# Scan stages with one operand tile in three segments, a backward scan in place, decay pieces first and a ring of two bank pairs

## The edit

`rows` and `b_diag` have one buffer instead of two, and a tile is loaded in three segments of 16 steps, dt and u/b apart; each segment waits for the fills that last read it. The dt rows move to partition 64, so that a fill reads only the partitions it uses. The c rows get a semaphore of their own and are loaded first. The ring has two pairs of banks. In row and col the six decay fills come first and the six drive fills after them (seq keeps them in turn); the forward scan writes the one tile `ahead`, and the backward scan writes over `drive`. ScalarE's first drive piece of a step then waits until the backward reduction of two half-tiles ago has read that tile, and the wait of the backward scan for the reduction before it is gone.

```diff
@@ -44,7 +44,9 @@
 
 B_COPIES = ((0, 3, 0), (3, 2, 1), (5, 1, 2))
 NCOMBO = sum(n for _, n, _ in B_COPIES)
-ROW_DT = NCOMBO * SEQ
+ROW_U = NCOMBO * SEQ
+ROW_DT = 64
+ROWS_DT = slice(ROW_DT, ROW_DT + PARTS * SEQ)
 ROWS = 128
 REC = 2 * DI + NS
 RECORD = PARTS * REC + NCOMBO * NS
@@ -438,8 +440,15 @@
     DIRS = 1 if carried else 2
     GROUP = 8
     FILLS = 2 * (STEPS // GROUP)
-    RING = 3
+    RING = 2
     SETS = STEPS // 16
+    SEG = STEPS // 3
+
+    def piece(n):
+
+        if carried:
+            return n % 2 == 0, n // 2
+        return n < FILLS // 2, n % (FILLS // 2)
 
     spread_f = sb("spread_f", [ROWS, 128])
     spread = sb("spread", [ROWS, 128], BF16)
@@ -452,7 +461,7 @@
         inputs = [sb(f"inputs{i}", [128, DI, SLOTS]) for i in range(2)]
     else:
         drive = [sb(f"drive{i}", [128, HD, SLOTS]) for i in range(2)]
-        state = [sb(f"state{i}", [128, HD, SLOTS]) for i in range(2)]
+        ahead = sb("ahead", [128, HD, SLOTS])
     y_sb = [[sb(f"y_sb{i}_{d}", [128, SETS, DI]) for d in range(DIRS)] for i in range(2)]
     if carried:
         neg_a = sb("neg_a", [128, DI])
@@ -466,7 +475,9 @@
     c_loaded = sem("c_loaded")
     zeroed = sem("zeroed")
     a_ready = sem("a_ready")
-    loaded = [sem(f"loaded{i}") for i in range(2)]
+    c_loads = [sem(f"c_loads{i}") for i in range(2)]
+    dt_loads = [sem(f"dt_loads{i}") for i in range(3)]
+    u_loads = [sem(f"u_loads{i}") for i in range(3)]
     filled = sem("filled")
     decay_out = sem("decay_out")
     drive_out = sem("drive_out")
@@ -477,7 +488,8 @@
     summed = [sem(f"summed{d}") for d in range(2)]
     y_copied = [sem(f"y_copied{d}") for d in range(2)]
     y_stored = [sem(f"y_stored{i}") for i in range(2)]
-    LOADS = NCOMBO + PARTS + SEQ + 1
+    DT_LOADS = PARTS
+    U_LOADS = NCOMBO + SEQ
     PER = STEPS // GROUP
     ZEROED = 5
 
@@ -519,16 +531,34 @@
                 i, k, b = at
                 if since(i, 2):
                     sp.wait_ge(c_built, i - 1)
-                    sp.wait_ge(filled, FILLS * (2 * i - 2))
-                par, done = k % 2, loaded[k % 2]
-                for q, n_q, _ in B_COPIES:
-                    for part in range(n_q):
-                        sp.dma_start(rows[par][(q + part) * SEQ:(q + part + 1) * SEQ], u_view(b, k, part, DI)).then_inc(done, 16)
-                for part in range(PARTS):
-                    sp.dma_start(rows[par][ROW_DT + part * SEQ:ROW_DT + (part + 1) * SEQ], u_view(b, k, part, 0)).then_inc(done, 16)
-                for s_ in range(SEQ):
-                    sp.dma_start(b_diag[par][s_:ROW_DT:SEQ, :, s_ * NS:(s_ + 1) * NS], b_view(b, k, s_)).then_inc(done, 16)
-                sp.dma_start(c_raw[par][:], c_view(b, k)).then_inc(done, 16)
+                sp.dma_start(c_raw[k % 2][:], c_view(b, k)).then_inc(c_loads[k % 2], 16)
+
+                def dt_segment(g):
+                    ts = slice(g * SEG, (g + 1) * SEG)
+                    if since(i, 1):
+                        sp.wait_ge(filled, FILLS * (2 * i - 1) + (4 * g + 4 if carried else 2 * g + 2))
+                    for part in range(PARTS):
+                        sp.dma_start(rows[ROW_DT + part * SEQ:ROW_DT + (part + 1) * SEQ, ts], u_view(b, k, part, 0)[:, ts]).then_inc(dt_loads[g], 16)
+
+                def u_segment(g):
+                    ts = slice(g * SEG, (g + 1) * SEG)
+                    if since(i, 1):
+                        sp.wait_ge(filled, FILLS * (2 * i - 1) + (4 * g + 4 if carried else FILLS // 2 + 2 * g + 2))
+                    for q, n_q, _ in B_COPIES:
+                        for part in range(n_q):
+                            sp.dma_start(rows[(q + part) * SEQ:(q + part + 1) * SEQ, ts], u_view(b, k, part, DI)[:, ts]).then_inc(u_loads[g], 16)
+                    for s_ in range(SEQ):
+                        sp.dma_start(b_diag[s_:ROW_U:SEQ, ts, s_ * NS:(s_ + 1) * NS], b_view(b, k, s_)[:, ts]).then_inc(u_loads[g], 16)
+
+                if carried:
+                    for g in range(3):
+                        dt_segment(g)
+                        u_segment(g)
+                else:
+                    for g in range(3):
+                        dt_segment(g)
+                    for g in range(3):
+                        u_segment(g)
             if at := s.at(3):
                 i, k, b = at
                 for d in range(DIRS):
@@ -546,7 +576,7 @@
 
         def step(s):
             i, k, trip = s.at(0)
-            pool.wait_ge(loaded[k], 16 * LOADS * (trip + 1))
+            pool.wait_ge(c_loads[k], 16 * (trip + 1))
             if since(i, 2):
                 for d in range(DIRS):
                     pool.wait_ge(summed[d], i - 1 if carried else 2 * i - 2)
@@ -563,24 +593,33 @@
         pe.wait_ge(a_ready, 1)
         pe.wait_ge(zeroed, ZEROED)
 
-        def fill(q, h, par, n):
+        def fill(q, i, h, n):
 
             bank = p_fill[n % RING]
-            t0 = (n // 2) * GROUP
+            is_decay, group = piece(n)
+            t0 = group * GROUP
             ch = slice(h * HD, (h + 1) * HD)
-
-            if since(q, 1) or n >= RING:
-                out = decay_out if (n - RING) % 2 == 0 else drive_out
-                pe.wait_ge(out, PER * q + (n - RING) // 2 + 1)
-            if n % 2 == 0:
+            if h == 0 and t0 % SEG == 0:
+                g = t0 // SEG
+                if is_decay:
+                    pe.wait_ge(dt_loads[g], 16 * DT_LOADS * (i + 1))
+                else:
+                    pe.wait_ge(u_loads[g], 16 * U_LOADS * (i + 1))
+            if n >= RING:
+                was_decay, was = piece(n - RING)
+                pe.wait_ge(decay_out if was_decay else drive_out, PER * q + was + 1)
+            elif since(q, 1):
+                was_decay, was = piece(n - RING + FILLS)
+                pe.wait_ge(decay_out if was_decay else drive_out, PER * (q - 1) + was + 1)
+            if is_decay:
                 for half in range(2):
                     ts = slice(t0 + half * GROUP // 2, t0 + (half + 1) * GROUP // 2)
-                    mm = pe.matmul(bank[:, half, 0:HD * GROUP // 2].rearrange("p (t c) -> p t c", c=HD), spread[:], rows[par][:, ts, ch], start=True, stop=True)
+                    mm = pe.matmul(bank[:, half, 0:HD * GROUP // 2].rearrange("p (t c) -> p t c", c=HD), spread[ROWS_DT, :], rows[ROWS_DT, ts, ch], start=True, stop=True)
             else:
                 for t in range(GROUP):
                     half, col = divmod(t, GROUP // 2)
-                    mm = pe.matmul(bank[:, half, col * HD:(col + 1) * HD], b_diag[par][:, t0 + t, :],
-                                   rows[par][:, t0 + t, ch], start=True, stop=True)
+                    mm = pe.matmul(bank[:, half, col * HD:(col + 1) * HD], b_diag[0:ROW_U, t0 + t, :],
+                                   rows[0:ROW_U, t0 + t, ch], start=True, stop=True)
             mm.then_inc(filled, 1)
 
         def reduce(q, h, par, d, one):
@@ -592,8 +631,9 @@
             for j in range(4):
                 for col in range(4):
                     t = 16 * one + 4 * col + j
+                    state = ahead if d == 0 else drive[h]
                     mm = pe.matmul(p_y[d][32 * col:32 * col + 32, one * HD:(one + 1) * HD],
-                                   c_diag[par][:, t, :], state[d][:, :, 1 + t], start=(j == 0), stop=(j == 3))
+                                   c_diag[par][:, t, :], state[:, :, 1 + t], start=(j == 0), stop=(j == 3))
             if one == SETS - 1:
                 mm.then_inc(summed[d], 1)
 
@@ -621,11 +661,9 @@
             if cur:
                 q, place, trip = cur
                 h, par = place % 2, place // 2
-                if h == 0:
-                    pe.wait_ge(loaded[par], 16 * LOADS * (trip + 1))
             for n in range(FILLS):
                 if cur:
-                    fill(q, h, par, n)
+                    fill(q, 2 * trip + par, h, n)
                 if carried and fwd and fwd[1] % 2 == 1 and n % (FILLS // SETS) == FILLS // SETS - 1:
                     reduce_tile(2 * fwd[2] + fwd[1] // 2, fwd[1] // 2, n // (FILLS // SETS))
                 if n % 2 == 1 and not carried:
@@ -650,7 +688,7 @@
             return bank[:, :, 0:HD * GROUP // 2].rearrange("p g (t c) -> p c g t", c=HD)
 
         def place_of(tile, n):
-            t0 = 1 + (n // 2) * GROUP
+            t0 = 1 + piece(n)[1] * GROUP
             return tile[:, :, t0:t0 + GROUP].rearrange("p c (g t) -> p c g t", g=2)
 
         def copy_y_tile(i, par):
@@ -675,16 +713,19 @@
                     act.wait_ge(summed[0], 2 * trip + place // 2 - 1)
             for n in range(FILLS):
                 if cur:
-                    if n % 2 == 0 and not carried:
+                    is_decay, group = piece(n)
+                    if is_decay and not carried:
                         act.wait_ge(filled, FILLS * q + n + 1)
                         act.activation(place_of(decay[h], n), pieces(p_fill[n % RING]), ACT.Exp,
```

(27 more changed lines are left out.)

## The program it belongs to

```python
# first layer, for xs the rows and then the columns: 384 sequences of 48 steps
A_bar = exp(dt[:, :, None] * A)
h = A_bar * h + dt[:, :, None] * B[:, None, :] * x[:, :, None]   # step by step, 16 states a channel
y = einsum('bdn,bn->bd', h, C)
y1 = scan(xs, reverse=False); y2 = scan(xs, reverse=True)
...
# second layer: one sequence of 2304 tokens per image, forward only, the state carried throughout
deltaA  = exp(delta[..., None] * A)
deltaBu = (delta * u)[..., None] * B[:, :, None, :]
h = deltaA * h + deltaBu
y = einsum('bds,bs->bd', h, C)
```

## The kernel as it stood

| | before |
|---|---|
| median of 3 runs | 8407.14 us |
| profiled execution, its time | 8404.64 us |
| profiled execution, its span | 8402.8 us |
| VectorE busy | 7352.0 us (87%) |
| TensorE busy | 5892.6 us (70%) |
| GpSimd busy | 4597.2 us (55%) |
| ScalarE busy | 4455.5 us (53%) |
| granted TensorE clock, mean | 0.791 |
| DMA queue 1, share of 16 engines | 39.2% |
| row scans, first and last start | 904.7 and 2834.4 us |
| col scans, first and last start | 2895.2 and 4827.9 us |
| seq scalings, first and last start | 6424.5 and 7919.6 us |
| y store in row and col, median issue to landing | 2.4 us |

### Profiler output for the unedited kernel

The page is one execution under the profiler, slowest core; times in us unless marked ns, Lnnn a source line. Parts: engine busy times, 40 slices in busy tenths (PEclk is TensorE's granted clock), DMA queues, the critical chain, the costliest instruction groups (busy, mean ns, idle before and its releaser), DMA issues. The chain is left out here.

```text
span 8402.8 us, 167778 instructions
## 1 busy us (share of the span) xinstructions
PE 5892.6 (70%) x64808; PEld 3631.1 (43%) x64808; DVE 7352.0 (87%) x4089; ACT 4455.5 (53%) x6051; POOL 4597.2 (55%) x2228
## 2 busy tenths in 40 slices
PE   5666577777777577777777789976664666666687
PEld 2333355555555455555555545533332333333343
DVE  9999799999999799999999922269996999999855
ACT  5666455555555455555555411135554666666565
POOL 8888688777777488787787600038883000000001
PEclk7555788888888788888888899975556777787788
DMA  2233434334434334444334255522224554555344
GB/s 68 85 92 87 54 51 54 51 50 53 52 52 51 43 50 52 52 53 53 50 52 52 42 152 145 146 74 84 90 84 71 55 56 55 54 56 55 60 115 98
DMA packets 1178643, 577.57 MB, mean 69 GB/s; under 512 B 949260, under 2 KB 1108120, under 8 KB 1175704
## 3 DMA queue, kind: packets, MB, share of 16 engines
q1 hardware_dynamic: 1178008, 568.29, 39.2%
HBM read 355.76 MB, written 212.34 MB: 68 GB/s over the span
## 5 line engine op out<-in xcount | busy, mean ns | idle before, releaser
L770 DVE TENSOR_TENSOR_SCAN col_state<-col_decay,col_drive 128x4704 f32<-128x4704 f32 x192 | 1913.8, 10041 | 64.6 <-ACT col_drive L685 35.8
L770 DVE TENSOR_TENSOR_SCAN row_state<-row_decay,row_drive 128x4704 f32<-128x4704 f32 x192 | 1913.7, 10039 | 62.8 <-ACT row_drive L685 36.8
L554 POOL TENSOR_TENSOR c_diag<-col_c_raw,col_mask 128x96 f32<-128x96 f32 x192 | 1529.2, 7994 | 464.3 <-PE col_p_y L595 352.6
L554 POOL TENSOR_TENSOR c_diag<-row_c_raw,row_mask 128x96 f32<-128x96 f32 x192 | 1497.4, 7829 | 453.5 <-PE row_p_y L595 375.0
L383 DVE SCALAR_TENSOR_TENSOR p_acc<-p_xpad,p_conv_w,p_acc 96x384 f32<-96x384 f32 x1536 | 1320.7, 930 | 0.0
L595 PE MATMUL col_p_y<-col_state,c_diag 128*32 128x96 f32 x18432 | 923.9, 353 | 452.3 <-DVE col_state L770 279.0
L595 PE MATMUL row_p_y<-row_state,c_diag 128*32 128x96 f32 x18432 | 913.3, 353 | 387.0 <-DVE row_state L770 265.5
L680 ACT ACTIVATE col_decay<-col_p_fill,col_neg_a 128x768 f32<-128x768 f32 x576 | 559.5, 971 | 912.8 <-PE col_p_fill L578 658.5
L680 ACT ACTIVATE row_decay<-row_p_fill,row_neg_a 128x768 f32<-128x768 f32 x576 | 559.2, 971 | 836.3 <-PE row_p_fill L578 571.3
L746 DVE TENSOR_TENSOR_SCAN seq_inputs<-seq_decay,seq_inputs 128x1568 f32<-128x1568 f32 x288 | 984.3, 3418 | 3.2
L595 PEld LDWEIGHTS col_p_y<-col_state,c_diag 128*32 128x32 f32 x18432 | 635.1, 131 | 583.3 <-DVE col_state L770 287.3
(11 more groups left out here) (124 smaller groups left out, 9713.3 us busy)
## 6 DMA issues: line engine op xcount, KB each, us to landing
rows<-rec_dram SPq DMA_DIRECT2D x1296, 144.0 KB
rec_dram<-p_rec SPq DMA_DIRECT2D x288, 324.0 KB, 3.2
xact_dram<-p_xact SPq DMA_DIRECT2D x96, 288.0 KB, 3.3
y_dram<-row_y_sb SPq DMA_DIRECT2D x96, 288.0 KB, 2.4
y_dram<-col_y_sb SPq DMA_DIRECT2D x96, 288.0 KB, 2.4
merge_y_in<-y_dram SPq DMA_DIRECT2D x96, 288.0 KB
merge_y_in<-y_dram SPq DMA_DIRECT2D x576, 48.0 KB
b_diag<-rec_dram SPq DMA_DIRECT2D x1152, 9.0 KB
```

What stands on the lines that cost most here:

```text
L554: c = pool.tensor_tensor(c_diag[k][:, j::4, j * SEQ:(j + 1) * SEQ], c_raw[k][:, j::4].unsqueeze(2).broadcast_to([128, STEPS // 4, SEQ]), m ...
L770: dve.tensor_tensor_scan(flat(state[d][:])[:, way], flat(decay[h][:])[:, way], flat(drive[h][:])[:, way], 0.0, ALU.mult, ALU.add).then_inc ...
```

## Expected

The prediction took VectorE to bound all three scan stages. From 8407 us it added 80 us net for row and col and 335 us for seq, the ring's wait included: 8822 us, range 8610 to 9020.

## Timing with the edit

New time over old: 1.1909, so slower.

The changed kernel takes 10011.58 us (median of 4 runs, 10003.12 to 10019.08) against 8405.85 us before (median of 4): the ratio is 1.1909, with a 95% interval of 1.1888 to 1.1930. It is 1,606 us slower; the prediction said 8822 us, at most 9020.

A forecast was written before the change was run, and what follows sets the result against it.

The forecast's parts named there:

- What bounds the stages: All three scan stages: VectorE bounds them; in row and col its scans run nearly back to back, so little to gain.
- The in-place backward scan, 25 us a stage: Row and col: the backward scan no longer waits for the previous backward reduction, worth perhaps 25 us a stage.
- Row and col, 80 us net: Row and col: y store queued behind the last u segment loses 1 to 2 us per 96 tiles; net +80 us.
- Seq, 335 us: Seq: with one operand tile, loading stops overlapping; cycle 37.6 to 39.5 us against 31.4, 300 to 390 us, +335 taken.
- 9 us to the next release: Seq: from segment 2's landing to the next fill 3, about 9 us of scalings, exposed fills and one scan.
- The ring of two, 202 us in seq: Seq: second scaling of each pair can't be filled ahead; 0.70 us for 288 pairs, 202 us, included in the +335.
- The range: Whole kernel: 8610 to 9020 us, the low end being the ring's wait alone.
- a slower queue and longer y waits: Whole kernel: the case given for the range's high end, 9020 us.

## Review

### Why the prediction was wrong

**The main cause.** The kernel went from 8405.85 to 10011.58 us because SyncE, which issues all loads one after the other, needs a time for each transfer that does not shrink with it, and cutting the loads into three segments made 51 transfers a tile out of 17. The prediction (8822 us, 8610 to 9020) took a tile's issue in seq from before the change, 26.2 us, with at most 2 us more for the smaller transfers, and put the lateness of the y store that is queued behind the loads at 1 to 2 us. These two sizes are the steps that failed: the issue took 34.4 us, and each wait for the store 16.7 us. A `b_diag` transfer holds SyncE 0.73 us whether it carries 9 or 3 KB, about 0.92 us with what lies between two of them; 24 instead of 8 cost some 15 us more a tile. In a single operand tile these stand on the path: the u segments may only start once the old tile has been read. With `b_diag` loaded whole again into two buffers, 8 transfers a tile, the kernel took 8591.38 us; with two buffers but still 24 transfers, 10008.07 us; with one buffer and 8 whole transfers, row and col took 1961.6 and 1963.9 us against 2477 in the changed kernel. So in row and col it is the number of transfers, not of buffers. In seq both count, as `b_diag` in one buffer can only be loaded between the last fill of one tile and the first of the next: it takes 2063.0 us in the changed kernel, 2064.8 with the second buffer alone, 2155.5 with the fewer transfers alone, and 1736.0 with both.

**What bounds the stages: right for the kernel before.** The prediction said that VectorE bounds all three. Its busy time moved only from 7352.0 to 7365.1 us, so that what was lost is idle time before its scans and scalings: it grew by 534, 532 and 538 us in row, col and seq. In the changed kernel the loads and the store bound these stages, not VectorE.

**The in-place backward scan, 25 us a stage: the size fits, but no run shows it alone.** The prediction gave row and col this much for the wait for a reduction that goes. In the changed kernel it can't be seen. With `b_diag` whole in two buffers and three pairs of banks, row and col are 23 and 21 us shorter than before, and row's wait for a reduction falls from 25.9 to 0.2 us. That kernel also has the decay pieces first and the rows in segments, so the gain can't be put down to the scan alone. The whole takes 8374.97 us, 0.9957 times before.

**Row and col, 80 us net: the mechanism right, the size wrong by more than ten times.** The prediction said that the y store, now queued behind the last u segment, would make ScalarE late, for 1 to 2 us on each of 96 tiles. The wait is there, 45 times in row (us in all, times, longest; the waits of ScalarE in the changed kernel, then with `b_diag` whole in two buffers):

```profile
ACT row_y_sb L702 <- DMA y_dram<-row_y_sb: 753.0, 45, 20.2
```

```profile
ACT row_y_sb L706 <- DMA y_dram<-row_y_sb: 182.5, 41, 7.1
```

In the changed kernel it is 16.7 us each time, of which 12.5 us reach VectorE (561.4 us in 45 waits): the stages lost 537 and 535 us. At 4.5 us a time, as with `b_diag` whole in two buffers (182.5 us in 41 waits), the wait is hidden behind the 20 us of scanning. With the y store issued first the kernel took 9123.53 us, so 888 us of the loss ran through this wait. The step that failed is the size of the issue ahead of the store: from the first u segment to the end of the store SyncE issued for 32 us in one tile of row (3014.67 to 3046.72). With `b_diag` whole in two buffers, 8 transfers instead of 24, the same stretch took 16.1 us in one tile and 18.7 us in another, and VectorE waited for a reduction for 14.7 us in the whole row stage.

**Seq, 335 us: the chain right, its largest term wrong.** The prediction built a cycle for a tile out of one tile's issue (26.2 us), its landing (2.4) and 9 us to the next release, and gave the smaller transfers 2 us more. One tile in the trace has 34.4 us of issue and 10.1 us for the landing and the release together, where 11.4 were said. So the issue alone is too small, by 6 to 8 us, on each of 48 tiles: 300 to 390 us, and the shorter landing and release gave back 60 of them. Seq lost 229 us more than said (564 against 335). The 26.2 us were read off whole transfers and taken as a time for a quantity of data. Part of them was waiting, as the issue of the u rows shows (min/median/max ns, before the change):

```profile
L526 SPq DMA_DIRECT2D rows<-rec_dram x864: 277/712/3923, 866.3 to 7862.4; - x173
```

The shortest is 277 ns for a whole transfer, and after the change the median is 278 ns for a third of the data. Eight whole `b_diag` transfers took 11.89 us in the prediction's tile, and 7.3 to 7.8 us in the kernel that loads `b_diag` whole into two buffers. What SyncE waited for before isn't shown. Without that waiting there is left a time for each transfer, and that tripled. The Trainium skill, "DMA: Bandwidth & Descriptors", section "Anatomy of one DMA — SWDGE (gpsimd) path", says of transfers issued from GpSimd that their fixed cost is "dominated by **completion latency**, not setup latency". These loads are issued from SyncE, and here the issue weighed more: from the end of a segment's last issue to the first matmul that waited for it passed 1.4 us (8516.77 to 8518.19), while the segment's 17 issues took 11.1 us.

**The ring of two, 202 us in seq: right as a cost, and hidden as foreseen.** The prediction priced a second decay fill that two pairs of banks leave exposed before every second scaling, and counted it as part of the load cycle. With `b_diag` whole in two buffers a third pair of banks takes the kernel from 8591.38 to 8374.97 us, 216 us, 188 of them in seq. The exposed fill is seen in the changed kernel, 0.53 us from the matmuls' start to the scaling:

```profile
8504.53 0.49 PE L617 MATMUL seq_p_fill<-rows,seq_spread 24*128 24x384 bf16 x2 [0.43 <-DVE seq_decay L768]
...
8505.06 0.96 DVE L768 TENSOR_TENSOR seq_decay<-seq_p_fill,seq_neg_a 128x768 f32<-128x768 f32 x1 [0.59 <-PE seq_p_fill L617]
```

In the changed kernel a third pair gives seq only 29 us, since the loads set the cycle. It brings row and col 44 and 42 us, which was not expected.

One thing of seq stays open. TensorE's mean granted clock in the middle of seq, as a share of full speed, was 0.79 before the change, 0.64 in the changed kernel, 0.65 with `b_diag` whole in two buffers and 0.70 with three pairs of banks as well; the median decay matmul of a fill took 336, 495, 494 and 470 ns. No run parts this from the loads and the ring, so how much of the 188 us, and of the 49 us by which seq stays longer than before in the last of these, is slower fills is not shown.

**The range.** Its high end, 9020 us, allowed for "a slower queue and longer y waits", but both come from the number of transfers and grew together.

### What to carry to other kernels

Count the transfers on an issuing queue, not the bytes: read the shortest issue time of each kind from the trace, add what lies between two issues (0.92 us from one `b_diag` issue to the next here, for 0.73 us each), multiply by the new number of transfers, and put the sum beside the stretch in which they may be issued. A median far above the shortest (712 against 277 ns here) has waiting in it and tells nothing of a smaller transfer. When a load is cut into pieces and its buffer becomes single, look at what else stands in the same queue behind it: here a small store, 0.86 us of issue for two, turned 15 us more of issue ahead of it into a wait of the engine that frees the fills. A cost that is hidden behind another (the ring's 188 us in seq) is found by a run that takes the larger one away first.

### What the runs showed of the hardware

- The issue of a `b_diag` transfer (6 partitions of pieces of 32 bytes) took 0.727 us at 3 KB and 0.728 us at 9 KB, that of a `rows` transfer (8 partitions, 48 KB) 0.28 us. The larger transfer is the cheaper to issue. Why is not settled. The Trainium skill, "DMA: Bandwidth & Descriptors", section "Why a DMA increments its semaphore by 16 and not by 1", says that a transfer runs on the largest number of engines, up to 16, that divides the slowest dimension of both its sides, and that the issuing sequencer itself writes the part of the semaphore that the unused engines don't. By that the two kinds may differ in engines; no run here changed the shape.
- With the same bytes the time that the packets took fell from 39.2% of 8402.8 us to 24.6% of 10016.6 us, from about 3,290 to 2,460 us of all 16 engines. The slower pace is not the main reason: with `b_diag` whole in two buffers, and the rows still in segments, it was 30.2% of 8586.6 us, about 2,590 us, at nearly the pace of before. So most of the fall came with the new loads of the rows (thirds of 48 KB, dt from partition 64 on); why is not shown.
